# One ring of seven PSUM banks for scores, maxima and row transposes, and a maximum pass that runs five slots less ahead

## The chip, the cores and the metric

The kernel runs on one core of one Trainium2 chip. Its engines work side by side, each through its own instruction list: TensorE (PE, with its weight loads shown apart as PEld), VectorE (DVE), ScalarE (ACT), GpSimd (POOL) and SyncE (SP, which issues the DMAs). They wait for each other through semaphores. The metric is the device time of one execution in microseconds, the median of several runs.

## The reference

A block of one attention layer and one gated feed-forward branch on the same normalised input, for x of shape 2 x 1024 x 512 in f32:

```
xn = layernorm(x)
q, k, v = split(clip(xn @ w_qkv.T, -8, 8));  q = layernorm(q)*q_w + q_b;  k = layernorm(k)*k_w + k_b
scores = (q . k) / 4 + slope[h] * (j - i)      32 heads of 16 dims, only j <= i
s = softmax(scores) @ v @ w_out.T
g = silu(xn @ W.T + bias + sum of 8 LoRA branches)
out = x + s * g
```

Two batches times 32 heads make 64 pairs; four heads of one batch make a "quad", so there are 16 quads.

## The kernel before

It has three stages: `project_stage` (all projections, norms and the gate's input, about the first 230 us of the trace), `attend_stage` (230 to 775 us) and `combine_stage` (the output projection, to the end). The change touches the attention stage.

**Two passes over the scores.** For each quad the kernel first computes scores with queries on the partitions and takes each row's maximum (the *maxima*: TensorE at line 989, mask matmuls at 975, VectorE's TENSOR_REDUCE at 1125). Then it computes the scores again with keys on the partitions and takes the exponential (the *exponents*: TensorE at line 1011, ScalarE at 938 or 940). The negated maxima get into the second product as two extra contraction rows of qT. To get there they travel: VectorE splits them in a high and a low part (1131 to 1138, function `split`), TensorE transposes them to rows (`turn_rows`, 1036), ScalarE copies the rows out of PSUM (`copy_rows`, 907), and SP sends them with four 4 KB DMAs into qT (`send_rows`, 837; semaphores `m_in`). Query columns 0 to 511 of a quad (c=0) and 512 to 1023 (c=1) travel apart. GpSimd masks the diagonal blocks of the probabilities (895), TensorE multiplies them with the values (`apply_v`, 1028), ScalarE copies the sums (`take_output`, 917), TensorE turns them back (`turn_output`, 1044) and VectorE normalises them (`normalise`, 1145 and 1148).

**Slots and units.** The maxima of a quad are 19 *slots*: six for c=0 (table MAX0), thirteen for c=1 (MAX1). A slot takes two PSUM banks, g=0 and g=1 (two of the four heads each; their two matmuls use different halves of the array's rows and run side by side). The exponents of a quad are 12 *units*, u=0 to 7 for c=1 and u=8 to 11 for c=0, each a block of 128 keys by up to 512 queries. A unit of more than 256 queries has two pairs of banks, a smaller one has one.

**The order.** TensorE's list is written out by hand in `step(n, ...)`. A step holds units 0 to 7 of quad n and units 8 to 11 of quad n+1; `SPREAD` deals 20 slots (19 of maxima, one for `turn_output`) over the units by width, so that a unit reads: exponents, a slot, `apply_v` of the unit two before, exponents, a slot. Step FIRST (n=-1) has only units 8 to 11, the steps 0 to 11 stand in a loop of three, 12 to 14 are written out, and LAST (n=15) has only units 0 to 7. Which maxima a slot computes is shifted against the units: 9 slots of quad 0 (`HEAD_R`) are done ahead of step FIRST, and the last slots are dealt in step 14, of which only ten are left.

**PSUM.** Eight banks: the exponents have a ring of two slots of two banks (`ering`, banks 2 to 5), the maxima and the output turns a ring of three single banks (`rring`, banks 0, 1 and 6), and bank 7 sums the values. A maxima bank is written again three maxima banks later (`free`), an exponent slot two exponent slots later, after ScalarE's one instruction over both of its banks:

```
pe.wait_ge(red_done, 2 * slot + g - RRING + 1)        # maxima, RRING = 3
pe.wait_ge(exp_done, exp_base(n, left) + use - ERING + 1)   # exponents, ERING = 2
```

**SP's list at the start of the stage** is: stores of the last q and k tiles, constant rows (`load_rows`, semaphore `ones_in`, waited for before step FIRST), load of quad 1, more stores, the c=0 rows of quad 0, load of quad 2, the 1 MB of w_out, and then the steps. In a step it sends the c=1 rows of quad n+1 (transposed at u=8), loads quad n+3 (16 DMAs, some 1.9 MB), and sends the c=0 rows of quad n+2 (transposed at u=11).

Of the kernel before, what the change touches and what calls it, by code (L numbers as in the profile page):

```python
# [12 lines left out]
P = 128  # L13
# [57 lines left out]
def unit_slots(u):  # L71

    return 2 if unit_cols(u)[1] > CW // 2 else 1
# [6 lines left out]
def diag_before(u):  # L80
# [4 lines left out]
MAX0 = [[(0, 0, 0), (0, 4, 1), (1, 0, 0), (1, 4, 1)], [(0, 1, 0), (1, 1, 0)],  # L85
        [(0, 2, 0)], [(1, 2, 0)], [(0, 3, 0)], [(1, 3, 0)]]
MAX1 = [[(0, 4, 0)], [(1, 4, 0)], [(0, 5, 0)], [(1, 5, 0)], [(0, 5, 1), (1, 5, 1)], [(0, 6, 0)], [(1, 6, 0)],
        [(0, 6, 1)], [(1, 6, 1)], [(0, 7, 0)], [(1, 7, 0)], [(0, 7, 1)], [(1, 7, 1)]]
N0, N1 = len(MAX0), len(MAX1)
LEAD = 3  # L90
# [7 lines left out]

R1, R0, TURN_R, NRED = N1 - LEAD, N1 - LEAD + N0, N1 + N0 - 1, N1 + N0 + 1
HEAD_R = N0 + LEAD  # L100
PRE_R = NRED - 1
# [18 lines left out]
def after_slot(r):  # L120

    return next(u for u in range(NU + 1) if u and SPREAD[2 * u - 1].stop > r)


U_ROWS1 = after_slot(R1 + 2)
U_ROWS0 = min(NU - 1, after_slot(R0 + 2))
U_TAKE1 = NU1 - 1 + LAG
U_TAKE0 = LAG - 1


FULL_E = sum(unit_slots(u) for u in range(NU)) + 2
STEP1_E = sum(unit_slots(u) for u in range(NU1))
STEP0_E = FULL_E - 2 - STEP1_E
ERING, RRING = 2, 3
FIRST, LAST = QUADS, 0


def red_base(n, left):
    if left == FIRST:
        return HEAD_R  # L140
    if left == LAST:
        return HEAD_R + PRE_R + (QUADS - 2) * NRED + R1 + 1
    return n * NRED + HEAD_R + PRE_R


def has_slot(left, r):

    if left == FIRST:
        return r != TURN_R
    return left >= 2 or r == TURN_R or (left == 1 and r < R1)  # L150


def red_use(left, r):
    return sum(has_slot(left, x) for x in range(r))


def red_bank(n, s, left, r, g):

    first = red_base(n, left) if left in (FIRST, LAST) else s * NRED + HEAD_R + PRE_R
    return (2 * (first + red_use(left, r)) + g) % RRING  # L160


assert FULL_E % ERING == 0


def exp_base(n, left):
    if left == FIRST:
        return 1
    if left == LAST:
        return 1 + 2 + STEP0_E + (QUADS - 1) * FULL_E - 1  # L170
    return n * FULL_E + 3 + STEP0_E


def has_unit(left, u):
    return left < FIRST if u < NU1 else left >= 1


def exp_use(left, u):

    rows = (left >= 1 and U_ROWS1 <= u) + (left >= 2 and U_ROWS0 <= u)  # L180
    return rows + sum(unit_slots(x) for x in range(u) if has_unit(left, x))


def exp_bank(n, left, use):
    first = exp_base(n, left) if left in (FIRST, LAST) else 3 + STEP0_E
    return (first + use) % ERING


def half_base(n, left):
    if left == FIRST:  # L190
        return 0
    return n * (FULL_E - 2) + STEP0_E


def half_use(left, u):
    return sum(unit_slots(x) for x in range(u) if has_unit(left, x))


def rows1_use(left):
    return exp_use(left, U_ROWS1) - 1 - (left >= 2 and U_ROWS0 <= U_ROWS1)  # L200


def rows0_use(left):
    return exp_use(left, U_ROWS0) - 1


assert U_ROWS0 > U_ROWS1


def build(nc, x_in, w_qkv, q_w, q_b, k_w, k_b, w_out, lora_a, lora_b, ffn_w, ffn_bias, lora_w, alibi, out):  # L210
    with ExitStack() as ctx:
# [21 lines left out]
        turner = Turner(nc, sem, sb, [bank[2], bank[3]], ident, scratch)  # L233
# [19 lines left out]
        attend_stage(nc, sem, psum, bank, turner, quad_in, qT, kT, v_all, ident, mask_q, mask_k, attn, w_out, wo_hi, wo_lo, stage)  # L253
# [121 lines left out]
def project_stage(nc, sem, bank, turner, quad_in, v_all, z_all, ident, mask_q, mask_k, qT0, kT0, ones,  # L375
                  x_in, w_qkv, q_w, q_b, k_w, k_b, lora_a, lora_b, ffn_w, ffn_bias, lora_w):
    WG = 4
    with ExitStack() as ctx:
# [53 lines left out]
        out_bank = bank[4:8]  # L432
        prep_bank = [bank[2], bank[3]] + out_bank
# [328 lines left out]
def attend_stage(nc, sem, psum, bank, turner, quad_in, qT, kT, v_all, ident, mask_q, mask_k, attn, w_out, wo_hi, wo_lo, stage):  # L762
    with ExitStack() as ctx:
# [39 lines left out]
        turn_after = {0: 0, 1: 1, 3: 2, 5: 3}  # L803

        wo_after = {1: 0, 3: 1}
# [9 lines left out]
        def slot_pieces(r):  # L815

            if r < R1:
                return 1, MAX1[LEAD + r]
            if r < R0:
                return 2, MAX0[r - R1]  # L820
            return 2, MAX1[r - R0 - (r > TURN_R)]

# [3 lines left out]
        def masked_number(n, left, u):  # L826
            return diag_before(u) - DIAG1 if left == FIRST else n * DIAG + (DIAG - DIAG1) + diag_before(u)

        with nc.Block() as block:
            @block.sync  # L830
            def _(sp):
# [15 lines left out]
                sp.wait_ge(exp_done, 1)  # L847
                send_rows(0, 0)
# [4 lines left out]
                def step(n, s, i, left):  # L853
                    if left >= 1:
                        sp.wait_ge(exp_done, exp_base(n, left) + rows1_use(left) + 1)
                        send_rows((s + 1) % BUFS, 1)
                    if BUFS <= left < FIRST:

                        sp.wait_ge(exp_done, exp_base(n, left) + exp_use(left, NU1 - 1) + unit_slots(NU1 - 1))
                        quad_in.load(sp, n + BUFS, s, qT[s], kT[s])  # L860
# [42 lines left out]
            def _(act):  # L903
# [15 lines left out]
                def step(n, s, i, left):  # L919
# [32 lines left out]
                    if left == LAST:  # L952
                        take_output(n, left, NU1 - 1, 1)
# [401 lines left out]
```

## Time and profile before

| | us |
|---|---|
| median of 3 runs | 844.28 (842.39 to 845.08) |
| the profiled execution | 839.49 |
| its span | 837.7 |
| TensorE busy in the span | 754.6 (90%) |
| VectorE busy | 576.6 (69%) |
| ScalarE busy | 417.4 (50%) |

Busy time is time with an instruction in flight. A busy TensorE is not an idle-free one: a matmul that runs alone, since the bank of its partner is not free yet, counts as busy for its whole time. Within the steady steps of the attention stage VectorE is busy for four fifths of the time. The granted clock of TensorE is 1.0 (2.4 GHz) in most of the span and 0.5 (1.2 GHz) in a stretch at the start of the attention stage.

### The profile page before, as it was taken

To read this page: it belongs to the slowest core of one execution; us is meant where nothing else is said; L and a number is where in the kernel's file an instruction comes from. 1 tells how busy PE (TensorE), PEld (TensorE's weight loads), DVE (VectorE), ACT (ScalarE), POOL (GpSimd) and SP (SyncE) were. 2 spreads that over 40 slices of the span, in tenths; PEclk is the share of its full clock that TensorE was granted. 3 is DMA by queue.
4 is the path that set the end of the run, shared out by engine and by line. 5 is a ranking of instruction groups with operands and counts; after the bars stand their busy time and mean duration, and the time that the engine had idled before them with its cause. 6 is when DMAs were issued, how large, how long until landed. Compare 5 with 4: busy or idle time off the path is not lost. (4 is left out here: it accounts for less than half of the span.)

```text
span 837.7 us, 16430 instructions
## 1 busy us (share of the span) xinstructions
PE 754.6 (90%) x5261; PEld 451.0 (54%) x5261; DVE 576.6 (69%) x1083; ACT 417.4 (50%) x586; POOL 152.6 (18%) x247
## 2 busy tenths in 40 slices
PE   2899999999968989989989889889989889889898
PEld 2688888888844444444444444444444444433686
DVE  1666666566567678778788777788688778751475
ACT  2213333333330556656566656656556566578332
POOL 3002112212230111211211212202112212211220
PEclk9899999999975699999999999999999999999899
DMA  9403233224739225625616625517517427000244
GB/s 293 160 26 118 96 102 125 88 90 130 163 91 197 66 34 65 97 34 64 89 30 72 80 39 72 76 31 84 72 24 95 62 36 96 3 2 1 88 163 150
DMA packets 44738, 71.24 MB, mean 85 GB/s; under 512 B 10372, under 2 KB 27988, under 8 KB 44652
## 3 DMA queue, kind: packets, MB, share of 16 engines
q1 hardware_dynamic: 44636, 67.60, 41.7%
q0 software_dynamic: 64, 3.15, 0.9%
q8 instruction: 22, 0.36, 0.2%
q14 instruction: 16, 0.13, 0.1%
HBM read 47.46 MB, written 24.12 MB: 85 GB/s over the span
## 5 line engine op out<-in xcount | busy, mean ns | idle before, releaser
L1125 DVE TENSOR_REDUCE top<-psum 128x1 f32<-128x512 f32 (+3 forms) x608 | 370.0, 657 | 93.2 <-PE psum L989 57.1
L938 ACT ACTIVATE prob<-psum 128x1024 f32<-128x1024 f32 (+1 forms) x256 | 244.8, 971 | 178.9 <-PE psum L1011 177.8
L989 PE MATMUL psum<-kT,qT 60*128 60x512 f32 (+3 forms) x768 | 200.2, 416 | 33.8 <-DVE top L1125 29.4
L1028 PE MATMUL psum<-prob,vq 128*32 128x512 f32 (+3 forms) x1536 | 169.0, 512 | 4.9 <-ACT oT L917 3.7
L1011 PE MATMUL psum<-qT,kT 63*128 63x512 f32 (+3 forms) x768 | 151.5, 411 | 12.1 <-ACT prob L938 9.7
L895 POOL TENSOR_SCALAR_AFFINE_SELECT prob<-prob 128x512 f32<-128x512 f32 x128 | 80.5, 634 | 440.5 <-ACT prob L938 213.2
L989 PEld LDWEIGHTS psum<-kT,qT 60*128 60x128 f32 x768 | 105.8, 196 | 94.0 <-DVE top L1125 73.7
L1011 PEld LDWEIGHTS psum<-qT,kT 63*128 63x128 f32 x768 | 73.3, 192 | 136.7 <-ACT prob L938 91.9
L975 PE MATMUL psum<-mask_k,mask_q 64*128 64x128 bf16 (+1 forms) x704 | 96.3, 275 | 6.7 <-DVE top L1125 4.6
L302 POOL TENSOR_TENSOR part<-full,part 128x512 fp32r<-128x512 f32 x32 | 41.2, 1289 | 190.8 <-ACT part L298 190.6
L615 PE MATMUL psum<-wt_hi,xT_hi 128*128 128x512 f32 x256 | 73.1, 407 | 1.3 <-DVE wt_lo L698 1.3
L615 PE MATMUL psum<-wt_hi,xT_lo 128*128 128x512 f32 x256 | 68.9, 391 | 0.0
L615 PE MATMUL psum<-wt_lo,xT_hi 128*128 128x512 f32 x256 | 68.6, 390 | 0.0
L295 ACT ACTIVATE full<-psum,ln 128x256 f32<-128x256 f32 x64 | 32.6, 560 | 50.7 <-PE psum L284 36.6
L940 ACT ACTIVATE prob<-psum 128x512 f32<-128x512 f32 x64 | 51.7, 808 | 5.3 <-PE psum L1011 5.3
L615 PEld LDWEIGHTS psum<-wt_lo,xT_hi 128*128 128x128 f32 x256 | 48.1, 188 | 10.6
L615 PEld LDWEIGHTS psum<-wt_hi,xT_lo 128*128 128x128 f32 x256 | 48.0, 188 | 10.3
L975 PEld LDWEIGHTS psum<-mask_k,mask_q 64*128 64x128 bf16 x704 | 31.1, 97 | 39.0 <-issue 20.9
L1028 PEld LDWEIGHTS psum<-prob,vq 128*32 128x32 f32 x1536 | 30.7, 109 | 36.9 <-POOL prob L895 12.7
L615 PEld LDWEIGHTS psum<-wt_hi,xT_hi 128*128 128x128 f32 x256 | 44.8, 189 | 8.3 <-DVE wt_lo L698 1.3
L735 DVE TENSOR_SCALAR qk<-psum 128x512 f32<-128x512 f32 x32 | 22.1, 692 | 31.0 <-PE psum L615 31.0
L545 ACT ACTIVATE sd<-mv,eps 128x1 f32<-128x1 f32 x16 | 4.7, 295 | 57.7 <-DVE mv L678 57.7
(89 smaller groups left out, 568.2 us busy)
## 6 DMA issues: line engine op xcount, KB each, us to landing
kT<-k_scratch SPq DMA_DIRECT2D x96, 128.0 KB
qT<-q_scratch SPq DMA_DIRECT2D x96, 128.0 KB
q_scratch<-part SPq DMA_DIRECT2D x32, 256.0 KB, 2.2
k_scratch<-part SPq DMA_DIRECT2D x32, 256.0 KB, 2.2
xt<-_attn_hidden_states_dram SPq DMA_DIRECT2D x16, 256.0 KB, 2.7
xc<-_attn_hidden_states_dram SPq DMA_DIRECT2D x16, 256.0 KB, 2.7
out_dram<-y SPq DMA_DIRECT2D x16, 256.0 KB, 2.0
kT<-alibi_scratch SPq DMA_DIRECT2D x32, 96.0 KB
```

What stands on the lines that cost most here:

```text
L295: act.activation(self.full[par][:, x, :], self.qk_bank[par][:, x * 2 * P:(x + 1) * 2 * P], ACT.Identity, bias=self.ln[:, 2 * i + 1, c:c + ...
L302: pool.tensor_tensor(self.part[1][par][:, :, :], self.full[par][:, :, :], self.part[0][par][:, :, :].bitcast(F32), ALU.subtract).then_inc( ...
L615: mm = pe.matmul(out_bank[which], a[t % 2][:, c, :], w[:, c, wcols], start=(j == 0 and c == 0), stop=(j == 2 and c == DC - 1))
L735: v.tensor_scalar(pair[:, i, t % 2, :], out_bank[i], -CLIP, CLIP, ALU.max, ALU.min).then_inc(qk_clip, 1)
L895: pool.affine_select(out=prob[u % NPROB][:, :, 0:P], in_=prob[u % NPROB][:, :, 0:P], compare_op=ALU.is_ge, fill=0.0, base=0, pattern=[[0, ...
L938: act.activation(prob[u % NPROB][:, 2 * j:2 * j + 2, 0:w], src[:, :, 0:w], ACT.Exp).then_inc(exp_done, 1)
L940: act.activation(prob[u % NPROB][:, :, 0:w].rearrange("r (p g) w -> r p g w", p=2), src[:, :, 0:2 * w].rearrange("r g (p w) -> r p g w", p ...
L975: return pe.matmul(dst, mask_q[j][rows, P * g:P * (g + 1)], src, start=start, stop=stop)
L989: mm = pe.matmul(rring[banks[g]][:, x * w:(x + 1) * w], qT[s][rows, p, qb * P:(qb + 1) * P], kT[s][rows, p, kc * CW:kc * CW + w], start=no ...
L1011: mm = pe.matmul(dst[:, g, k * w:(k + 1) * w], kT[s][rows, p, kb * P:(kb + 1) * P], qT[s][rows, p, q0:q0 + w], start=True, stop=True)
L1028: mm = pe.matmul(out_t[32 * h:32 * h + 32, q0 - CW * c:q0 - CW * c + w], vq[s][:, kb, h, :], prob[u % NPROB][:, h, 0:w], start=(u == first ...
L1125: v.tensor_reduce(dst, src, AX.X, ALU.max).then_inc(red_done, 1)
```

## The change

The two rings become one ring of seven single banks (0 to 6), which all users share in the order of TensorE's list: every bank of an exponent pair, of a maxima slot, of a row transpose (one bank) and of `turn_output` has a *place* in a step (82 places, rounded up to 84), its bank is the place modulo 7, and before a write TensorE waits for the reader of the place seven before (`bank_free`). ScalarE reads each bank of an exponent pair with an instruction of its own, 128x512 where it was 128x1024, and so each has its own count in `exp_done`.

The table of maxima is one list of 19 (MAX). Its shift against the units is five slots less: 4 slots ahead of step FIRST (HEAD) where there were 9, and 15 of quad 15 in step 14 where there were 10. With this the rows move: those of c=0 are transposed at u=3 of the step in whose u=8 they are needed (before: at u=11 of the step ahead of it), those of c=1 at u=9 (before: u=8), needed at u=0 of the next step. In SP's list the c=0 rows of quad 0 now stand behind the load of quad 2 and w_out, in step FIRST; in a step both sends stand ahead of the load. Step FIRST gets an output turn of the identity, the two turns of w_out become slots 0 and 1 of step LAST.

```diff
-MAX0 = [[(0, 0, 0), (0, 4, 1), (1, 0, 0), (1, 4, 1)], [(0, 1, 0), (1, 1, 0)],
...
-LEAD = 3
...
+HEAD = 4
+TURN_R, NRED = 18, NMAX + 1
...
+def slot_at(r):
+
+    i = HEAD + r - (r > TURN_R)
+    return 1 + i // NMAX, i % NMAX
...
+RING = 7
...
+def places():
...
+        for j in range(2):
+            if j < unit_pairs(u):
+                exp_at[u, j] = at
+                for g in range(2):
+                    owner[at] = ("exp", n_exp)
+                    at, n_exp = at + 1, n_exp + 1
+            for r in SPREAD[2 * u + j]:
+                red_at[r] = at
+                for g in range(2):
+                    owner[at] = ("red", 2 * r + g)
+                    at += 1
...
+PLACES = -(-len(OWNER) // RING) * RING
...
-        ering = [psum[:, 2 + 2 * i:4 + 2 * i, :] for i in range(ERING)]
-        rring = [bank[0], bank[1], bank[6]]
-        out_t = bank[7]
+        ring, out_t = bank[0:RING], bank[RING]
...
-                sp.wait_ge(exp_done, 1)
-                send_rows(0, 0)
+                if HEAD_ROWS:
+                    sp.wait_ge(exp_done, 1)
+                    send_rows(0, 0)
                 quad_in.load(sp, 2, 2, qT[2], kT[2])
...
+                    for c in sorted(range(2), key=lambda c: ROWS_U[c]):
+                        if has_rows(left, c):
+                            sp.wait_ge(exp_done, exp_number(n, left, ROWS_AT[c]) + 1)
+                            send_rows((s + ROWS_Q[c]) % BUFS, c)
                     if BUFS <= left < FIRST:
...
-                                if ns == 2:
-                                    act.activation(prob[u % NPROB][:, 2 * j:2 * j + 2, 0:w], src[:, :, 0:w], ACT.Exp).then_inc(exp_done, 1)
...
+                                    if np == 2:
+                                        act.activation(prob[u % NPROB][:, 2 * j + g, 0:w], src[:, 0:w], ACT.Exp).then_inc(exp_done, 1)
...
+                def bank_free(n, left, at):
+
+                    back, of = at - RING, left
...
+                    if kind == "exp":
+                        pe.wait_ge(exp_done, exp_base(before, of) + count(of, "exp", back) + 1)
+                    else:
+                        pe.wait_ge(red_done, 2 * red_base(before, of) + count(of, "red", back) + 1)
```

(HEAD_ROWS is 0, ROWS_U is [3, 9], ROWS_Q is [1, 1].)

What TensorE waits for within a step: first unit 2 of a step in the loop, before. Lines 1011 are the exponents, 989 the maxima, 1028 the values; exp_done is counted by ScalarE, red_done by VectorE.

```order
L1007 REGISTER_ALU
L1011 MATMUL psum<-qT,kT 128x512 [waits exp_done]
L1011 MATMUL psum<-qT,kT 128x512
L968 ISA
L989 MATMUL psum<-kT,qT 128x512 [waits red_done]
L968 REGISTER_ALU
L989 MATMUL psum<-kT,qT 128x512 [waits red_done]
L1022 ISA
L1028 MATMUL psum<-prob,vq 32x512 [waits exp_done,o_taken]
```

The same place in the changed kernel; there 1059 are the exponents, 1038 the maxima and 1076 the values.

```order
L1010 REGISTER_ALU
L1059 MATMUL psum<-qT,kT 128x512 [waits exp_done]
L1012 REGISTER_ALU
L1059 MATMUL psum<-qT,kT 128x512 [waits red_done]
L1012 REGISTER_ALU
L1038 MATMUL psum<-kT,qT 128x512 [waits red_done]
L1010 REGISTER_ALU
L1038 MATMUL psum<-kT,qT 128x512 [waits exp_done]
L1070 ISA
L1076 MATMUL psum<-prob,vq 32x512 [waits exp_done,o_taken]
```

The order of the matmuls is as it was; each of the four banks has its own wait now, and two of them wait for the other reader: an exponent bank for VectorE, a maxima bank for ScalarE.

At the start of the attention stage TensorE's list before reads as follows (284 turns the last q and k tiles, 1036 transposes the c=0 rows of quad 0; the row that waits for ones_in is the first of step FIRST).

```order
L284 MATMUL psum<-ident,qk 128x128 [waits qk_full,qk_norm]
L284 MATMUL psum<-ident,qk 128x128 x3
L989 MATMUL psum<-kT,qT 128x512 [waits red_done] x6
L1036 MATMUL psum<-ident,mcol 32x128 [waits m_cols0,qk_full]
L989 MATMUL psum<-kT,qT 128x512 [waits red_done,ones_in]
L989 MATMUL psum<-kT,qT 128x512 [waits red_done]
```

And in the changed kernel (316 turns the tiles, 1038 and 1024 are the maxima and their masks, 1082 transposes the rows).

```order
L316 MATMUL psum<-ident,qk 128x128 [waits qk_full,qk_norm]
L316 MATMUL psum<-ident,qk 128x128 x3
L1038 MATMUL psum<-kT,qT 128x512 [waits red_done,ones_in,qk_full]
L1038 MATMUL psum<-kT,qT 128x512 [waits red_done]
L1024 MATMUL psum<-mask_k,mask_q 128x128 x4
L1038 MATMUL psum<-kT,qT 128x512
L1038 MATMUL psum<-kT,qT 128x512 [waits red_done]
L1024 MATMUL psum<-mask_k,mask_q 128x128 x4
L1038 MATMUL psum<-kT,qT 128x512 [waits red_done] x6
L1082 MATMUL psum<-ident,mcol 32x128 [waits m_cols0,red_done]
```

The wait for the constant rows stood behind nine slots and the first row transpose, and stands behind four slots now; the transpose came to stand five slots behind it.

SP's list in the same stretch, before: 311 stores k, 837 sends maxima rows, 343 and 348 load a quad.

```order
L311 DMA k_scratch<-part_1 128x2x256 [waits qk_hi]
L311 DMA k_scratch<-part_1 128x2x256 [waits qk_lo]
L837 DMA qT<-mrow 2x4x128 [waits exp_done]
L837 DMA qT<-mrow 2x4x128 x3
L343 DMA kT<-alibi_scratch 12x2x1024
L348 DMA kT<-k_scratch 16x2x1024 x3
```

In the changed kernel, the end of the load of quad 2 and what follows it (375 and 380 load a quad, 877 loads w_out, 862 sends rows).

```order
L375 DMA qT<-alibi_scratch 12x2x1024
L380 DMA qT<-q_scratch 16x2x1024 x3
L877 DMA qk<-in_L_attn_w_out_dram 128x4x512 [waits qk_stored1,qk_stored0]
L862 DMA qT<-mrow 2x4x128 [waits exp_done]
L862 DMA qT<-mrow 2x4x128 x3
```

The first send of rows was ahead of the load of quad 2 and of w_out, and is behind both now.

## Rows read from the trace of the kernel before

**Rows 1.** Waits over the span: total us, times, longest us.

```profile
PEld psum L1011 <- ACT prob L938: 91.9, 137, 1.0
PEld psum L989 <- DVE top L1125: 73.7, 127, 1.8
...
PE psum L989 <- DVE top L1125: 29.4, 82, 1.5
...
PE psum L1011 <- ACT prob L938: 9.7, 17, 0.7
```

**Rows 2.** Windows, one step, units 0-8 and 9-11: busy PE, PEld, DVE, ACT, POOL, clock, DMA.

```profile
698.87:724.57 25.70, 22.79 (x199) 10.76 (x201) 21.01 (x38) 15.28 (x18) 3.73 (x6) 1.00 0.39 47
724.57:730.37 5.80, 5.59 (x53) 2.73 (x51) 4.18 (x10) 4.13 (x7) 1.86 (x3) 1.00 0.01 1
```

**Rows 3.** Timeline of TensorE, unit 5 of that step: start us, us, idle before.

```profile
710.13 0.39 PE L989 MATMUL psum<-kT,qT 60*128 60x512 f32 x2
710.37 0.34 PE L1011 MATMUL psum<-qT,kT 63*128 63x384 f32 x2
710.54 0.39 PE L989 MATMUL psum<-kT,qT 60*128 60x512 f32 x1
711.31 0.50 PE L989 MATMUL psum<-kT,qT 60*128 60x512 f32 x1 [0.38 <-DVE top L1125]
...
711.86 0.64 PE L1028 MATMUL psum<-prob,vq 128*32 128x256 f32 x8
```

**Rows 4.** Timeline of VectorE in that step.

```profile
699.23 2.48 DVE L1125 TENSOR_REDUCE top<-psum 128x1 f32<-128x512 f32 x4 [0.42 <-PE psum L989]
702.39 3.68 DVE L1125 TENSOR_REDUCE top<-psum 128x2 f32<-128x512 f32 x6 [0.68 <-PE psum L989]
...
714.61 0.17 DVE L1131 TENSOR_TENSOR top<-top 128x16 f32<-128x16 f32 x1
...
715.12 1.28 DVE L1125 TENSOR_REDUCE top<-psum 128x4 f32<-128x512 f32 x2
...
720.05 1.02 DVE L1125 TENSOR_REDUCE top<-psum 128x1 f32<-128x384 f32 x2 [0.54 <-PE psum L975]
```

**Rows 5.** Groups by line and shape, 300 to 765 us: busy us, mean ns.

```profile
L938 ACT ACTIVATE prob<-psum 128x1024 f32<-128x1024 f32 x177 | 180.5, 1024 | 140.4 <-PE psum L1011 139.3
...
L940 ACT ACTIVATE prob<-psum 128x512 f32<-128x512 f32 x30 | 17.8, 594 | 0.0
```

**Rows 6.** Timeline of the start of the attention stage.

```profile
248.36 0.80 PE L989 MATMUL psum<-kT,qT 60*128 60x512 f32 x2 [2.55 <-DMA kT<-low_k]
...
266.46 0.38 SPq L851 DMA_DIRECT2D qk<-in_L_attn_w_out_dram  x1
...
270.53 0.79 PE L1011 MATMUL psum<-qT,kT 63*128 63x512 f32 x2
...
282.27 0.63 PE L1011 MATMUL psum<-qT,kT 63*128 63x512 f32 x2
```

**Rows 7.** DMAs issued in 265 to 275 us: count, KB, us to landing.

```profile
qk<-in_L_attn_w_out_dram SPq DMA_DIRECT2D x1, 1024.0 KB, 14.1
```

**Rows 8.** Windows of that start; the last two numbers are DMA share and GB/s.

```profile
248.30:270.50 22.20, 18.44 (x75) 9.73 (x75) 16.41 (x30) 0.00 (x0) 0.00 (x0) 0.50 1.05 197
270.50:282.30 11.80, 10.73 (x54) 5.36 (x54) 6.15 (x12) 5.70 (x8) 1.90 (x3) 0.50 0.65 145
...
280.00:282.00 2.00, 1.63 (x14) 1.03 (x16) 0.00 (x0) 1.18 (x3) 0.63 (x1) 0.50 0.01 2
```

**Rows 9.** Timeline of TensorE, ScalarE and SP: the c=1 rows of one step.

```profile
528.11 0.28 PE L1036 MATMUL psum<-ident,mcol 128*32 128x128 f32 x1
...
528.93 0.25 ACT L907 ACTIVATE mrow<-psum 32x128 f32<-32x128 f32 x1
...
529.20 2.57 SPq L837 DMA_DIRECT2D qT<-mrow  x4
```

**Rows 10.** The page, DMA issues over the span: count, KB each, us to landing.

```profile
q_scratch<-part SPq DMA_DIRECT2D x32, 256.0 KB, 2.2
```

More of the change, by code:

```diff
@@ new lines, with has_rows, has_place @@
+EXP_AT, ROWS_AT, RED_AT, OWNER, FULL_E = places()
+PLACES = -(-len(OWNER) // RING) * RING
+FULL_X = FULL_E - 2
+def has_rows(left, c):
+    return ROWS_Q[c] <= left
+def has_place(left, at):
+    if at not in OWNER:
+        return False
+    kind, number = OWNER[at]
+    if kind == "red":
+        return has_slot(left, number // 2)
+    if at in ROWS_AT.values():
+        return has_rows(left, 0 if ROWS_AT[0] == at else 1)
+    return has_unit(left, max(u for (u, j), first in EXP_AT.items() if first <= at))
@@ L138, in red_base, with count, exp_base @@
+def count(left, kind, at=PLACES):
+    return sum(OWNER[x][0] == kind for x in range(at) if has_place(left, x))
+def exp_base(n, left):
+    if left == FIRST:
+        return HEAD_ROWS
+    if left == LAST:
+        return HEAD_ROWS + count(FIRST, "exp") + (QUADS - 2) * FULL_E + count(1, "exp") + FULL_E - count(2, "exp")
+    return n * FULL_E + HEAD_ROWS + count(FIRST, "exp")
 def red_base(n, left):
     if left == FIRST:
-        return HEAD_R
+        return HEAD
     if left == LAST:
-        return HEAD_R + PRE_R + (QUADS - 2) * NRED + R1 + 1
@@ L143, in red_base @@
[L143 to L171, printed above, removed]
@@ L174, in has_unit @@
[L174 to L189, printed above, removed]
+        return HEAD + (QUADS - 1) * NRED + count(1, "red") // 2
+    return (n + 1) * NRED + HEAD
@@ L190, in half_base, with unit_base, pairs_before @@
+def unit_base(n, left):
     if left == FIRST:
         return 0
[L192 to L207, printed above, removed]
+    return n * (FULL_X // 2) + sum(unit_pairs(u) for u in range(NU1, NU))
+def pairs_before(left, u):
+    return sum(unit_pairs(x) for x in range(u) if has_unit(left, x))
@@ L210, in build @@
+assert count(BUFS, "exp") == FULL_E == count(2, "exp") and count(2, "red") == 2 * NRED
+assert all(has_place(FIRST, at) for at in range(PLACES - 2 * RING, PLACES) if at in OWNER)
 def build(nc, x_in, w_qkv, q_w, q_b, k_w, k_b, w_out, lora_a, lora_b, ffn_w, ffn_bias, lora_w, alibi, out):
@@ L917, in take_output, with take_weights @@
                     act.activation(oT[c][:, :], out_t[:, :], ACT.Copy).then_inc(o_taken, 1)
+                def take_weights(n, left, slots):
+                    for r in slots:
+                        for x in range(2):
+                            if left == LAST and r in WO_SLOTS:
+                                act.wait_ge(red_out[x], red_base(n, left) + r + 1)
+                                act.activation(wo_hi[:, 2 * r + x, :], ring[(RED_AT[r] + x) % RING], ACT.Copy).then_inc(wo_hi_done, 1)
@@ new lines, in step @@
+                        slot = red_base(n, left) + count(left, "red", RED_AT[r]) // 2
+                        banks = [ring[(RED_AT[r] + g) % RING] for g in range(2)]
+                        if r == TURN_R:
+                            if left == FIRST:
+                                for c in range(2):
+                                    v.wait_ge(red_out[c], slot + 1)
+                                    v.memset(inv[:, 4 * c:4 * c + 4, :], 0.0).then_inc(red_done, 1)
+                            else:
+                                normalise(n, slot, banks)
+                        elif left == LAST:
+                            for x in range(2):
+                                dc = 2 * r + x
+                                v.wait_ge(wo_hi_done, dc + 1)
+                                v.tensor_tensor(wo_lo[:, dc, :], banks[x], wo_hi[:, dc, :].bitcast(F32), ALU.subtract).then_inc(red_done, 1)
+                        else:
+                            quad, k = slot_at(r)
+                            reduce(slot, banks, n + quad, k)
```

275 lines of the change are left out of this document (137 added, 138 removed), and 3 rows, old and new, of the table MAX.

## The prediction

> **What bounds the kernel now.** The change touches only the attention stage, so I read that stage alone, starting with the waits. Two lines top TensorE's list there: its weight loads for the exponents wait 91.9 us for ScalarE, those for the maxima 73.7 us for VectorE [rows 1]. A weight load may wait in the shadow of a matmul that is still streaming; what counts is the matmuls' own waits, and these are the other way round: 29.4 us for VectorE, 9.7 us for ScalarE [rows 1]. So the maxima's banks are the first suspect.
>
> Next, the windows of one steady step. It takes 25.70 us for units 0 to 8 and 5.80 us for units 9 to 11, together 31.5 us; in the first part TensorE has something in flight for 22.79 us and VectorE for 21.01 us, ScalarE for 15.28 us [rows 2]. Neither of the first two is full, which is how two engines look that wait for each other in turn.
>
> The timeline shows how. In unit 5 the first maxima slot is begun at 710.13 and TensorE goes on to the exponents at 710.37, 0.24 us later. The next slot is begun at 710.54 with one matmul only; its partner waits for VectorE until 711.31, and the values follow at 711.86: 1.32 us for a slot that could take 0.24 [rows 3]. Of these 1.1 us only 0.38 are shown as idle, since a lone matmul counts as busy; the idle column understates the loss. The reason is the ring of three: the second bank of a slot needs the first bank of the slot just before it read, and two slots with only exponents between them come 0.41 us apart (710.13 to 710.54), where VectorE needs 1.28 us for one [rows 3, 4].
>
> **The change, part by part.** Its own time is 839.49 us for a span of 837.7; the three runs have their median at 844.28, 4.8 us above. I work out a difference and take it from the median.
>
> *The ring.* Order and matmuls stay; what changes is which reader must be done. In the regular pattern (two exponent banks, two maxima banks) the place seven back of a slot's first bank is the second bank of the slot two before, as now. The second bank of a slot falls on an exponent bank, and the wait for the first bank of the slot just before moves one exponent pair on, to that pair's second bank. So TensorE may run one maxima bank further ahead; exponents keep their distance of two pairs. The stalls of the kind in [rows 3] then turn into a queue ahead of VectorE, and VectorE's own work sets the pace in units 0 to 8. That work, in the new deal of slots: it starts 0.36 us into the window (699.23) [rows 2, 4]; the last slot of the step before is a 384-wide one, 1.02 us, then slot 0, 1.28 us. Slot 1 comes too late for it (the place is like the 0.68 us idle at 702.39 [rows 4]; I take 0.5). Slots 1 to 15 are 13 of 1.28 and 2 of 1.02 us, 18.7 us. Two splits: three small instructions from 714.61 to 715.12, 0.5 us each, 1.0 us [rows 4]. Sum: 0.36 + 1.02 + 1.28 + 0.5 + 18.7 + 1.0 = 22.9 us. There the second exponent bank of unit 9 is let go (it needs the second bank of slot 15); units 9 to 11 hold only three slots, and keep their 5.8 us. A step takes 28.7 us, 2.8 less. Bounds: VectorE's busy time of a step, 21.01 + 4.18 = 25.2 us [rows 2], is the floor (6.3 less); with no relief it is 31.5, and above it only by the rival below. I take 28.7. The fourteen full steps (0 to 13) give 14 x 2.8 = 39 us.
>
> *ScalarE's halves.* 512 columns take 594 ns, 1024 take 1024 [rows 5]: a pair costs 2 x 594 - 1024 = 164 ns more, 20 pairs 3.3 us per step. ScalarE goes from 15.28 + 4.13 = 19.4 to 22.7 us, still below 28.7, so VectorE's pace hides it. Uncovered, it would be the third rival.
> The Trainium skill speaks against this edit: Perfetto Trace Analysis, Optimizing Scalar/DVE Operations, names some 51 ns of overhead per ScalarE instruction on PSUM and advises larger operations where the engine is saturated. By its figure a step would gain 20 x 0.051 = 1.0 us of ScalarE work (an estimate from that page), by the trace's durations 3.3; by neither is ScalarE the fullest engine.
>
> *The head.* Five slots ahead of step FIRST go, but they gain nothing: after the nine slots TensorE still stood 2.55 us for the constant rows, until 248.36 [rows 6]. Four slots only make that wait longer; step FIRST starts at 248.4 as now. It has the same fourteen slots ahead of unit 8 as now, and got there at 270.53 [rows 6].
>
> *The c=0 rows of quad 0.* Unit 8 of step FIRST needs them. Before, they were sent ahead of the load of quad 2; now they stand in SP's queue behind that load and w_out. The queue is full there: DMA share 1.05 over 248 to 270 us [rows 8]; w_out, issued at 266.46, landed 14.1 us later, at 280.6 [rows 6, 7], and from 280 on the DMA share is 0.01 [rows 8]. The same bytes are ahead, so the rows land at about 280.6, and unit 8 starts there instead of at 270.53: 10.0 us late. Behind this wait stands all of TensorE's list, so nothing fills it. Units 8 to 11 then take their 11.74 us (270.53 to 282.27) as before; TensorE was busy for 10.73 of 11.80 us at a clock of 0.50, the 1.2 GHz level [rows 6, 8], and I expect that clock to stay, since TensorE is idle in the wait. Cost: 10 us. Bounds: 0, if the rows overtake; 11, if the wait also spoils what follows.
>
> *Rows in the steady steps.* The c=1 rows are transposed at unit 9, 5.8 us ahead of their use instead of about ten. Their chain: transpose at 528.11, copied by 529.18, four DMAs issued until 531.77 [rows 9], and 2.2 us to landing from the row of the stores [rows 10], as no row shows these 4 KB ones: 5.9 us, of which 0.54 is ScalarE being busy with exponents (528.39 to 528.93). It just fits; I count 0, and up to 0.5 per step in the range. The c=0 rows have units 3 to 7, some 13 us, and may queue behind the load issued at unit 9; DMA is busy for 0.39 of units 0 to 8 [rows 2], so the queue has room for both: 0.
>
> *The end.* Step 14 gets five more slots, at VectorE's pace but with stalls gone, and step LAST, with ScalarE's 13 pairs at 0.164 us, loses up to 2: I count 0 for both together.
>
> Sum: -39 + 10 = -29 us. The execution: 839.5 - 29 = 810; the median: 844.3 - 29 = **815 us**.
>
> **The rivals.**
>
> *The rows overtake at the start.* Then no 10 us: 844.3 - 39 = 805. For it: the rows are 4 KB pieces, so a few of the 16 engines carry them. Against it: the full queue above, which leaves no engine idle before 276 or so.
> The Trainium skill has this as a rule: DMA: Bandwidth & Descriptors, Queues, rings and completion order, says that a copy may use fewer than 16 rings and that completion is not first-in, first-out per issuing engine. By it alone the rows could land 2.2 us after their issue at about 269, and the cost would be near 1 us. The share of 1.05 says that the rings in use were loaded too.
>
> *VectorE isn't fed back to back.* Between two slots with values and exponents between them TensorE needs longer than VectorE's 1.28 us; if its lead is not enough, about 0.25 us are lost at each of seven such places per step: 28.7 + 1.6 = 30.3 us, a gain of 1.2 x 14 = 17, and 844.3 - 17 + 10 = 837. For it: VectorE's waits for TensorE, 0.5 to 0.7 us long, stand all through [rows 4]. Against: they follow from the stalls of the ring of three.
>
> *The exponents become the pace (slower).* The 137 waits of weight loads for ScalarE [rows 1] are nine per step. If they are real and each pair now ends 0.164 us later, a step loses 9 x 0.164 = 1.5 us, and what the maxima gain is lost behind the shared ring, where a late exponent bank now also holds a maxima bank: 31.5 + 1.5 = 33.0 us, 844.3 + 21 + 10 = 875. From 30.8 us per step on (31.5 less 10/14) the kernel is slower. For it: the longest sum of the list of waits. Against: only 9.7 us of matmul idleness come from it, and ScalarE is the emptiest of the three.
>
> **How the numbers follow.** Chances: forecast 0.55, overtaking 0.10, badly fed 0.17, exponents 0.13, and 0.05 for ends that cancel. A measurement of this kernel tells 0.3%, 2.5 us, from no change. Faster: 0.55 + 0.10 + 0.17 = 0.82; same 0.05; slower 0.13. The forecast's own range: steps of 27.7 to 30.0 us (-53 to -21) with a start of 8 to 11 us gives 799 to 833. The badly fed case at 837 and the overtaking one at 805 lie close, so the range is 798 to 840; the slower rival is left out.
>
> **What would show it.** Right: the steady step near 28.7 us; VectorE busy for nearly all of units 0 to 8, with TensorE's waits on it spread over exponents too; unit 8 of step FIRST standing for some 10 us with w_out landing just ahead; exponents of 128x512 at about 594 ns, twice as many. Wrong: a step of 30 us or more (which engine is idle in units 0 to 8 tells which rival), no wait ahead of unit 8, or a wait ahead of unit 0 of each step, which would be the c=1 rows.

## The result, and the profile after

The changed kernel takes 814.9 us (median of 4 runs, 813.3 to 816.48) against 844.68 for the kernel before (842.39 to 846.68, 4 runs): a ratio of 0.9648, 95% interval 0.9617 to 0.968. The predicted 815 and the range 798 to 840 hold it. The profiled execution took 814.7 us for a span of 812.9, so the spans differ by 24.8 us; where in the program they part is worked out from the times at which four kinds of instruction start in both traces: the last of the project stage, the first exponents of step 0, the output turn of each step, and the last of all.

| stretch | predicted, us | measured, us |
|---|---|---|
| project stage | 0 | +1.2 |
| attention stage up to the first exponents of step 0 | +10 | +10.6 |
| steps 0 to 13, up to the turn of the last of them | -39 | -38.8 |
| step 14 and LAST | 0 | +2.9 |
| combine stage | 0 | -0.7 |
| span | -29 | -24.8 |

The table looks like a hit in its two large terms. Both owe part of that to accident, as the rows show. First the steady step of the changed kernel in the windows of [rows 2] (units 0 to 8, units 9 to 11); then, from the start, the stretch in which TensorE stands ahead of unit 8 and the one of units 8 to 11 behind it (window, length, busy PE, PEld, DVE, ACT, POOL, clock, DMA share, GB/s):

```profile
499.03:522.11 23.08, 22.83 (x194) 11.16 (x191) 21.24 (x39) 16.55 (x35) 3.73 (x6) 1.00 0.59 70
522.11:528.29 6.18, 6.07 (x58) 3.02 (x57) 3.70 (x9) 4.08 (x11) 1.90 (x3) 1.00 0.30 62
266.20:284.50 18.30, 0.04 (x2) 0.00 (x0) 1.36 (x3) 0.00 (x0) 0.00 (x0) 0.50 0.92 195
284.50:294.10 9.60, 9.43 (x74) 5.31 (x74) 5.47 (x13) 5.30 (x13) 1.67 (x3) 0.76 0.01 3
```

The step is 29.26 us, not 28.7: units 0 to 8 take 23.08 us where the sum said 22.9, units 9 to 11 take 6.18 where it let them keep 5.80. TensorE has something in flight for all but 0.36 us of the step; VectorE is the one with room. Its timeline in that step, with the rows that stand behind its two longest idle stretches, beside [rows 4]:

```profile
499.12 1.02 DVE L1176 TENSOR_REDUCE top<-psum 128x1 f32<-128x384 f32 x2
...
503.99 6.13 DVE L1176 TENSOR_REDUCE top<-psum 128x1 f32<-128x512 f32 x10
...
524.53 1.02 DVE L1176 TENSOR_REDUCE top<-psum 128x1 f32<-128x384 f32 x2 [1.01 <-PE psum L1024]
526.66 0.26 DVE L1196 RECIPROCAL inv<-psum 128x16 f32<-128x16 f32 x1 [1.11 <-PE psum L1095]
```

Ten reduces stand back to back (second row), so the queue ahead of VectorE is there; but in units 9 to 11 it is idle for 1.01 and 1.11 us (the last two rows), waiting for TensorE. In units 0 to 8 it waits for TensorE four times, 0.21 to 0.54 us.

The waits that answer to [rows 1] (total us, times, longest):

```profile
PEld psum L1059 <- ACT prob L969: 73.4, 112, 0.8
PEld psum L1038 <- DVE top L1176: 31.2, 76, 1.3
PEld psum L1059 <- DVE top L1176: 26.5, 45, 0.8
...
PE psum L1059 <- DMA qT<-mrow: 18.3, 1, 18.3
...
PE psum L1038 <- DVE top L1176: 4.1, 10, 0.8
```

The matmuls' own wait for VectorE, 29.4 us before, is 4.1, and exponents now wait for VectorE too, as a shared ring makes them. The wait for the DMA of qT is the new one at the start, and the only one of the attention stage for such rows. The group of the exponents over the whole span, against the 1024 and 594 ns of [rows 5]:

```profile
L969 ACT ACTIVATE prob<-psum 128x512 f32<-128x512 f32 (+1 forms) x512 | 258.1, 578 | 136.2 <-PE psum L1059 135.5
```

Its mean mixes two widths; the 384 of 128x512 alone take 605 ns. And the start, which answers to [rows 6]:

```profile
269.76 0.39 SPq L877 DMA_DIRECT2D qk<-in_L_attn_w_out_dram  x1
270.20 2.67 SPq L862 DMA_DIRECT2D qT<-mrow  x4
...
284.52 0.80 PE L1059 MATMUL psum<-qT,kT 63*128 63x512 f32 x2 [18.28 <-DMA qT<-mrow]
294.10 0.57 PE L1059 MATMUL psum<-qT,kT 63*128 63x512 f32 x2
```

TensorE came to unit 8 at 266.2, stood 18.28 us, and went on when the rows had landed, 14.3 us after their first DMA was issued and behind w_out.

What the step's table entry hides is a gain that has nothing to do with banks. In the kernel before, the 13 intervals from one output turn to the next take 31.45 to 31.50 us, but four of them 32.94 to 32.97. Two neighbours of either kind, and one interval of the changed kernel behind them (same columns):

```profile
376.07:409.01 32.94, 29.95 (x248) 14.11 (x247) 25.22 (x47) 19.65 (x24) 5.61 (x9) 0.95 0.51 68
409.01:440.48 31.47, 28.42 (x248) 13.52 (x246) 25.21 (x47) 19.55 (x24) 5.58 (x9) 1.00 0.45 57
```

```profile
408.93:438.19 29.26, 28.91 (x248) 14.19 (x246) 24.94 (x47) 20.63 (x44) 5.63 (x9) 1.00 0.52 68
```

In each of the four the granted clock was 0.5 (1.2 GHz) for one stretch of 3.4 us, which cost 1.5 us. The changed kernel has no such stretch in its steady steps; why they are gone was not tested. So 13 intervals gave 13 x 2.21 = 28.7 us by the ring and the shift and 6.0 us by the clock (and 0.3 by two shorter last ones). The other 3.8 us of the 38.8 come from step 0 up to its turn, 30.88 us before and 27.04 after: more than a step's 2.21, and here too the clock differs, 0.93 in that stretch before and 1.00 after.

### The profile page after: what moved, and what is told of

The parts are those of the page before. It is cut to its first block and busy times, and to the rows that moved or that the text cites. A ratio compares the mean times of both kernels' runs of the same rounds, so it can differ in the third digit from the quotient of the medians.

```text
span 812.9 us, 16730 instructions
## 1 busy us (share of the span) xinstructions
PE 744.3 (92%) x5263; PEld 452.4 (56%) x5263; DVE 571.2 (70%) x1085; ACT 435.0 (54%) x906; POOL 153.3 (19%) x247
## 5 line engine op out<-in xcount | busy, mean ns | idle before, releaser
L1176 DVE TENSOR_REDUCE top<-psum 128x1 f32<-128x512 f32 (+3 forms) x608 | 360.5, 655 | 73.5 <-PE psum L1024 55.4
L969 ACT ACTIVATE prob<-psum 128x512 f32<-128x512 f32 (+1 forms) x512 | 258.1, 578 | 136.2 <-PE psum L1059 135.5
L1038 PE MATMUL psum<-kT,qT 60*128 60x512 f32 (+3 forms) x768 | 176.9, 414 | 17.1 <-issue 10.7
L1059 PE MATMUL psum<-qT,kT 63*128 63x512 f32 (+3 forms) x768 | 162.6, 415 | 21.1 <-DMA qT<-mrow 18.3
L1076 PE MATMUL psum<-prob,vq 128*32 128x512 f32 (+3 forms) x1536 | 163.7, 498 | 3.7 <-POOL prob L919 1.3
L1059 PEld LDWEIGHTS psum<-qT,kT 63*128 63x128 f32 x768 | 77.3, 185 | 145.0 <-ACT prob L969 73.4
L1038 PEld LDWEIGHTS psum<-kT,qT 60*128 60x128 f32 x768 | 92.6, 193 | 69.6 <-DVE top L1176 31.2
L1024 PE MATMUL psum<-mask_k,mask_q 64*128 64x128 bf16 (+1 forms) x704 | 79.3, 273 | 1.2 <-PEq L488 1.2
L971 ACT ACTIVATE prob<-psum 128x512 f32<-128x512 f32 (+1 forms) x128 | 56.0, 493 | 18.1 <-PE psum L1059 17.9
L1024 PEld LDWEIGHTS psum<-mask_k,mask_q 64*128 64x128 bf16 x704 | 28.2, 97 | 27.5 <-issue 22.3
```

The costliest lines, as they stand in the source:

```text
L969: act.activation(prob[u % NPROB][:, 2 * j + g, 0:w], src[:, 0:w], ACT.Exp).then_inc(exp_done, 1)
L971: act.activation(prob[u % NPROB][:, g:QH:2, 0:w], src[:, 0:2 * w].rearrange("r (p w) -> r p w", p=2), ACT.Exp).then_inc(exp_done, 1)
L1024: return pe.matmul(dst, mask_q[j][rows, P * g:P * (g + 1)], src, start=start, stop=stop)
L1038: mm = pe.matmul(banks[g][:, x * w:(x + 1) * w], qT[s][rows, p, qb * P:(qb + 1) * P], kT[s][rows, p, kc * CW:kc * CW + w], start=not sever ...
L1059: mm = pe.matmul(ring[(at + g) % RING][:, k * w:(k + 1) * w], kT[s][rows, p, kb * P:(kb + 1) * P], qT[s][rows, p, q0:q0 + w], start=True, ...
L1076: mm = pe.matmul(out_t[32 * h:32 * h + 32, q0 - CW * c:q0 - CW * c + w], vq[s][:, kb, h, :], prob[u % NPROB][:, h, 0:w], start=(u == first ...
```

## The experiments

The theory to begin with was the prediction's: the ring takes the stalls away and VectorE then paces the step, the shift costs only at the start. Rivals: the shift does something to the step; the order of one shared ring shortens the step, and not the distance of seven places that it allows. (Both kernels use seven banks here, before as pools of four and three.)

**One part alone: the ring, with the old shift.**

```
-HEAD = 4
+HEAD = 9
-turn_after = {0: 0, 1: 1, 2: 2, 3: 3}
+turn_after = {0: 0, 1: 1, 3: 2, 5: 3}
 (and a step's load stands between its two sends of rows, as before)
```

> The ring of seven alone, with the old lead of the maxima: 9 slots ahead of step FIRST, 10 in step 14, the c=0 rows of quad 0 sent ahead of the load of quad 2 (c=1 rows go at unit 7). My theory: the ring brings all of the gain and the shorter lead only costs. Steady step 29.3 us as in the changed kernel; unit 8 of step FIRST starts as early as before the change (no wait of 18 us for the rows' DMA), which gives back some 7 us at the start and 3 at the end: 815 - 10 = 805 us. Rival: the shorter lead is what makes the step short (the rows' waits lie better); then the step is near 31 us and the time 835 or more.

Measured: 814.46 us, the changed kernel's time and 9 more than expected. But ten of its intervals took 27.9 us, 1.36 less than the changed kernel's, and three took 37 to 39. In each of the three, at the turn of the loop of three steps, TensorE stands without a releaser (timeline; then the window of the first of them):

```profile
370.36 0.50 PE L1044 MATMUL psum<-kT,qT 60*128 60x512 f32 x2
379.63 0.91 PE L1065 MATMUL psum<-qT,kT 63*128 63x512 f32 x2 [8.78 <-issue]
```

```profile
370.80:379.60 8.80, 0.06 (x2) 0.00 (x0) 1.29 (x2) 0.39 (x1) 1.22 (x2) 0.75 0.74 102
```

The clock fell to 0.5 in each, for 10 to 14 us. The queues differ too: the one of the kind "instruction" moved 49 packets in this run and 22 in the changed kernel (first e1, then the changed kernel):

```profile
q8 instruction: 49, 0.80, 0.5%
```

```profile
q8 instruction: 22, 0.36, 0.2%
```

In the changed kernel none of them lies between 371 and 648 us, in e1 they go on through every pass of the loop. That suggests that TensorE's code for the loop was loaded anew in each pass; the next two runs test it.

**The same code elsewhere.** In the built program the loop has 1,487 TensorE instructions in both kernels (a matmul and its weight load counted as two; the trace records 1,775 per pass); in e1 it begins 39 instructions further on, since more is written out ahead of it. Two runs move it by waits on a count that was reached long before: e1's by 187 instructions, the changed kernel's by just the 39.

```
+for _ in range(374):          # e5; 78 in e6, on the changed kernel
+    pe.wait_ge(loaded[0], LOADS)
 pe.wait_ge(turner.qk_full, ...)
```

> The ring of seven with the old shift (as in e1), and 374 waits on a long reached count put on TensorE ahead of the loop, where TensorE waits for rows anyway; two of them make one instruction, so that all later code of TensorE lies 187 instructions further on. What is at issue are e1's three steps of 37 to 39 us beside ten of 27.9: in each TensorE stands 7.6 to 9.1 us at the turn of the loop of three quads without a releaser, and the DMA queue of the kind instruction moves packets all through the loop, where the changed kernel has none between 370 and 647 us. Theory A (the loop's code no longer stays loaded, which depends on where it begins): with the shift the packets end after the first pass, all steps take 27.9 to 28.3, three times some 10 us go: 785 us, 781 to 790. Rival B (the quad's loads, which stand at the same time on the queue, or a stall of another kind at the turn): the stalls stay, 812 to 820.

> The changed kernel, with 78 waits on a long reached count on TensorE ahead of the loop (39 instructions), so that its loop begins and ends at the same instruction numbers as in e1. Nothing else is changed. Theory A (the place of the loop's code decides on the stalls at the turn): packets of the kind instruction all through the loop and three stalls of 7 to 9 us with the half clock behind them: 840 us, 832 to 850. Rival B (the place is of no account): 813 to 818, as the changed kernel.

Measured: e5 791.83 us (788.51 to 792.3, ratio 0.9375, 0.9346 to 0.9404), all steady intervals 27.7 to 27.9, 23 packets; e6 831.36 us (ratio 0.983, 0.9781 to 0.9879), 50 packets and three intervals of 33.3 to 33.7 with a stall like this one:

```profile
388.06 0.92 PE L1059 MATMUL psum<-qT,kT 63*128 63x512 f32 x2 [2.86 <-issue]
```

Only TensorE's list was changed, and the packets came and went with it. Theory A held in both directions, with a size smaller than expected in e6 (stalls of 2.8 to 3.2 us instead of 7 to 9, and a time just under the expected range) and with a price in e5 that the expectation had not counted: TensorE stood 19.84 us at the 187 instructions, some 106 ns each. In e1 it had stood 5.66 us in the same place for other things, so it came to the second quad's maxima 14.3 us later (262.63 instead of 248.32). Thirty-nine instructions that do nothing took back half of the change's gain.

**The start: rows first.**

```
-quad_in.load(sp, 2, 2, ...); turner.stored(sp, TILES); sp.dma_start(wo_raw, w_out)   # ahead of step FIRST
+step FIRST: send_rows(c=0), load of quad 2, send_rows(c=1), then stored and w_out
```

> The changed kernel with SP's list at the start in another order: c=0 rows of quad 0, load of quad 2, c=1 rows of quad 0, and only then w_out. My theory: the 18.3 us wait ahead of unit 8 is the queue ahead of these rows and nothing else; the rows then land some 4 us after they are sent, unit 8 starts near 266, unit 0 of step 0 some 15 to 18 us earlier, and the time is 798 to 801 us. Rival: the wait is due to the load of quad 1 and the stores that stand ahead of the rows in either order; then unit 8 gains at most 5 us and the time is 810 or more.

Measured: 804.89 us (ratio 0.9541, 0.951 to 0.9572), 10.0 under the changed kernel, with the same step of 29.26. TensorE's waits for rows there:

```profile
271.15 0.79 PE L1061 MATMUL psum<-qT,kT 63*128 63x512 f32 x2 [5.42 <-DMA qT<-mrow]
...
284.59 0.92 PE L1061 MATMUL psum<-qT,kT 63*128 63x512 f32 x2 [1.86 <-DMA qT<-mrow]
```

So w_out and the load of quad 2 were what the rows stood behind in SP's list: SP issued the first of them at 256.89 instead of 270.20, 13.3 us earlier. The gain is 4 to 7 us short of what was expected, since the rows still land 14.3 us after that, as they did behind w_out. Now the last stores of k stand just ahead of them, which took some 12.4 us to land.

**Six banks.**

```
-RING = 7
+RING = 6
```

> The changed kernel with a ring of six banks, one bank unused. My theory: the step is short because TensorE may run one maxima bank further ahead of VectorE; one bank less takes that away, and the step goes back to 31 us or more: 815 + 14 x 1.8 = 840 us. Rival: the order of one ring (each reader's bank given back in the order it is asked for) does it and not the depth: step 29.5, 818 us or less.

Measured: 852.15 us, ratio 1.0107 (1.0063 to 1.0151). The step is 31.35 us, before's 31.47 again. A window of nearly four steps:

```profile
408.80:534.00 125.20, 121.67 (x984) 56.45 (x981) 101.02 (x189) 82.32 (x177) 22.63 (x36) 1.00 0.46 65
```

Six shared banks do what seven in two pools did. So the order of one ring gives nothing by itself; the distance of seven places, which sharing the same seven banks opens, is the gain. (e3 has the changed kernel's shift; what that costs with six banks was not measured apart.) 12 us of the time were not expected: in two of three turns of the loop this kernel, too, stood for its code (3.69 and 2.84 us, 40 packets), although the code stands where the changed kernel has it.

**ScalarE's halves alone, in the kernel before.**

```
-act.activation(prob[...][:, 2 * j:2 * j + 2, 0:w], src[:, :, 0:w], ACT.Exp).then_inc(exp_done, 1)
+two activations, one for each bank; the second counts
```

> The kernel before with each exponent pair read by two ScalarE instructions, one a bank, and the pair given back after the second, as the only edit. My theory: ScalarE has room, 0.164 us more per pair are hidden: 844.7 us, within 3. Rival (the exponents are the pace): nine waits per step end 0.164 us later, 14 x 1.5 = 21 us more, 866 us; half of that if only half of these waits count.

Measured: 848.69 us, ratio 1.0055 (1.002 to 1.0091), so 4.1 us, one more than the margin of the theory: 0.19 per step, and two more stretches of half clock. The rival's 866 is far off. One step of it:

```profile
347.14:378.80 31.66, 28.41 (x249) 13.54 (x247) 25.21 (x47) 20.67 (x44) 5.63 (x9) 1.00 0.50 65
```

Twenty more instructions add 1.12 us to ScalarE's busy time (19.55 to 20.67), 56 ns each, and not 164: neighbouring ones overlap.

**Does VectorE pace the step?** Each reduce reads every second column (the maxima are then those of half the keys).

```
-v.tensor_reduce(dst, src, AX.X, ALU.max)
+v.tensor_reduce(dst, src[..., every second column], AX.X, ALU.max)
```

> The changed kernel, but VectorE takes the maxima over every second key alone, so each of its 608 reduces reads half as many columns (the softmax is then shifted by another maximum). Everything else, TensorE's work included, is as in the changed kernel. Theory A (VectorE paces the step of 29.26 us): the step falls to TensorE's own 26 to 27 us, 14 steps by 2.3 to 3.3 us, 770 to 785. Rival B (the hand-over of banks between TensorE and ScalarE, and TensorE itself, pace it): the step falls by less than 0.5 us, 808 to 816.

Measured: 805.22 us (799.15 to 810.24; a wide spread that no row explains), step 28.14. Four steps of it, then four of e10 below, which has full reduces:

```profile
408.05:520.58 112.53, 111.22 (x986) 53.50 (x984) 62.78 (x188) 82.00 (x176) 22.53 (x36) 1.00 0.57 71
```

```profile
392.60:504.63 112.03, 111.09 (x987) 54.94 (x985) 98.27 (x189) 81.87 (x176) 22.48 (x36) 1.00 0.52 71
```

Both theories missed. With VectorE at 56% the step still takes 28.1 us, TensorE being busy for 27.8 of them; a step of 26 to 27 is not to be had from VectorE. Yet 1.1 us of the 29.26 do hang on the reduces, and e10 saves about as much (1.26) with full reduces and VectorE busy for 88%. So VectorE is not the floor of 28. Whether TensorE's own work is, or its hand-over of banks with ScalarE, is not shown: in these four steps of e7 its weight loads for the exponents still wait 21.6 us for ScalarE, and a busy TensorE proves little, as the same matmuls keep it busy for 97% of a step of 31.35 us in e3 and for 27.6 us per step in e5. That the shift of the changed kernel puts some reduces where TensorE must wait for them is the reading that is left, and it is argued only.

**How far ahead?** e8 joins e5 and e2. e9 puts e8's waits where TensorE stands for weights anyway; e10 and e11 are e9 with another HEAD.

```
+for _ in range(156): pe.wait_ge(consts, 14)    # e9: ahead of the first matmul
+for _ in range(218): pe.wait_ge(consts, 14)    # e9: ahead of the layernorm gains' transposes
-for _ in range(374): pe.wait_ge(loaded[0], LOADS)
-HEAD = 9
+HEAD = 7                                       # e10; 12 in e11, with 170 in place of 218
```

> e5 with the start of e2: SyncE sends the rows of the first units before it loads quad 2, the second rows next, and w_out last. In e1 TensorE stood 4.93 us for the rows (until 285.81) with w_out issued ahead of them. Theory A (the two gains add up): e5's time less 4 to 8 us, some 778 us, 774 to 783 if e5 comes to 785. Rival B (w_out is then late at the end, or the start waits for the rows of projected queries and keys anyway): e5's time within 2 us.

> e8, but the 374 waits that move TensorE's code stand at the kernel's start, where TensorE stands 6.58 us for the first weights and 9.66 us for the layernorm gains anyway (156 ahead of the first, 218 ahead of the second), and no longer ahead of the loop, where they took 20.1 us in e8 (187 instructions; TensorE came to the second quad's maxima at 263.27, in e1 at 248.32). Theory: the waits are then hidden, the loop stays free of stalls, and some of the 15 us comes back, as far as the rows of the first quads don't take its place: 779 us, 775 to 784. Rival (TensorE then waits for the rows and the loaded queries until the same time): 787 to 791.

> e9 with HEAD = 7, so the maxima run two slots less far ahead than with 9, three more than with 4. The steady step was 29.26 us with 4 and 27.90 with 9. Theory A (the lead of the maxima sets how often TensorE waits for a bank): the step lies between, 28.2 to 28.9 us, and the time 5 to 14 us over e9. Rival B (the step of 4 comes from where the turns of the output and of the rows fall among the slots, and not from the lead): 27.9 us or less, within 3 us of e9.

> e9 with HEAD = 12, and 24 instructions fewer ahead of the loop so that its code stands where e9 has it: the maxima run three slots further ahead. Theory A (the lead sets the waits): the step falls a little below 27.9 us, 27.3 to 27.9, and the time is 0 to 8 us under e9. Rival B (27.9 is near TensorE's own time, or the places of the turns decide): the step is 27.9 us or more, and the time the same or up to 15 us over e9.

| run | HEAD | steady step, us | time, us | ratio, 95% |
|---|---|---|---|---|
| changed kernel | 4 | 29.26 | 814.9 | 0.9648 (0.9617 to 0.968) |
| e8 | 9 | 27.9 | 790.26 | 0.9356 (0.932 to 0.9392) |
| e9 | 9 | 27.9 | 785.44 | 0.9306 (0.9276 to 0.9337) |
| e10 | 7 | 28.0 | 783.86 | 0.9275 (0.9257 to 0.9293) |
| e11 | 12 | 34.1 to 38.5 | 892.98 | 1.0579 (1.0541 to 1.0617) |

e8 fell to its rival: with TensorE held up some 20 us by the waits, e5 already had no wait for rows, so there was nothing to give back. Its steps are those of e5:

```profile
402.03:513.61 111.58, 110.47 (x986) 54.20 (x984) 98.13 (x188) 82.08 (x176) 22.39 (x36) 1.00 0.56 71
```

In e9 the waits were not hidden either; the first matmul started at 14.25 instead of 6.58, and the gain was 4.8 us of the 11 expected. e10 sides with rival B in its time: between 7 and 9 the lead hardly matters, and the 1.26 us come only with 4. That the places of the turns are the reason, as that rival has it, is not shown. e11 missed altogether, by over 100 us, and shows the other end of the choice. Maxima that run further ahead need their quad earlier, and in every step TensorE stands 3.1 to 5.7 us for its load, as here:

```profile
331.98 1.03 PE L1036 MATMUL psum<-mask_k,mask_q 64*128 64x512 bf16 x3 [5.73 <-DMA qT<-q_scratch]
```

**The last one: e10 with 192 waits instead of 374**, all ahead of the layernorm gains' transposes, to give the start back.

> e10 (ring of seven, HEAD = 7, rows ahead of the load of quad 2 and of w_out), but with 192 waits (96 instructions) in place of 374, all of them where TensorE stands 9.66 us for the layernorm gains. In e9 and e10 the 156 ahead of the first matmul had put it off from 6.58 to 14.25 us, and the whole first stage with it by some 6 us. The loop's code then begins 91 instructions earlier than in e10. Theory: no packets of the kind instruction in the loop's later passes, steps of 28.0, and the 6 us come back: 778 us, 775 to 780. Rival A (this place of the code is a bad one): three stalls, 790 to 815. Rival B (the start waits for other things anyway): 782 to 785.

Measured: 804.93 us (799.12 to 808.18). The start came back (first output turn at 301.07 instead of 308.52), but rival A held: 50 packets, three intervals of 35.2 to 35.7 beside 28.0, with rows like

```profile
363.87 0.91 PE L1069 MATMUL psum<-qT,kT 63*128 63x512 f32 x2 [4.35 <-issue]
```

So e10 is the fastest kernel measured: 31 us under the changed one, 61 under the one before.

## Why the prediction came out where it did

*Ring and shift in the steady step: the stall rightly named, the pace wrong, small error in size.* "VectorE's own work sets the pace" is the step that failed. It gave 28.7 us, the trace 29.26 with VectorE busy for 24.94 of them. The sum of VectorE's work for units 0 to 8 came within 0.2 us of their time, but e7 shows that this is luck: with the reduces cut to half their columns the step falls only to 28.14. The stall of [rows 3] did go, as said (the matmuls' wait for VectorE fell from 29.4 to 4.1 us), and by the place that the forecast names, one maxima bank more of distance (e3 takes it back).

*The shift: taken as free in the steps, and it is not.* Ring with the old shift 27.9, with the new one 29.26 (e5 against the changed kernel): 14 x 1.36 = 19 us. Why 4 is bad and 7 is not was not settled; the reduces have a part in it (e7), which of them is open. "Units 9 to 11 keep their 5.8 us" missed by 0.38.

*The clock: not thought of.* 6.0 us came from four stretches of half clock that are gone. They filled most of the gap left by the step, 13 x 0.56 = 7.3 us, and step 0 gained 1 us more than the 2.8 counted for it; this is why the sum over the steps, 38.8 us, agrees with 39. That is luck.

*The start: the wait right, its size by two misses that nearly cancel.* Unit 8 was to be 10.0 us late, behind w_out and the load. It was 12.75 late against the project stage's end, as SP came to w_out 3.3 us later than before (269.76 instead of 266.46), 1.2 of it with the project stage: the last stores of k, for which w_out waits, took 11.9 us to land instead of 9.7. Units 8 to 11 then took 9.6 us instead of 11.74, since the clock was back at 1.0 for part of them and not at 0.50 as expected, and 10.6 us remained. e2 gave 10.0 back. The overtaking rival did not come true: the rows landed 14.3 us after their first issue, just behind w_out, and in e2, where w_out came later, 14.3 us again, behind the stores of k. The Trainium skill's DMA: Bandwidth & Descriptors, Queues, rings and completion order, says that completion is not first-in, first-out per issuing engine, which would allow it; neither run shows the rows ahead of what was issued before them.

*Rows in the steady steps: right at 0.* TensorE waits for such rows once in the whole span, at the start.

*ScalarE's halves: right that they are nearly hidden, too large in size.* They cost 0.19 us per step (e4, in the old pools). The 3.3 us of extra work were taken from durations, and these overlap: ScalarE is busy for 20.63 us of the changed kernel's step, not 22.7, and e4 has 56 ns per added instruction. The Trainium skill's Perfetto Trace Analysis, Optimizing Scalar/DVE Operations, names some 51 ns. With that the trace agrees; the forecast's own estimate from it, 1.0 us per step, was the better one.

*The end: too low.* Counted as 0, measured +2.9: step 14 with five more slots +1.35, LAST +1.54. The bound of 2 for LAST held.

*The rivals.* Badly fed, 30.3 us a step: the trace's 29.26 lies between it and the forecast. In kind the runs are nearer to this rival, as VectorE does wait for TensorE; but in units 0 to 8 it does so four times and not seven, and the long idle rows, up to 1.11 us, are in units 9 to 11, which it did not name. Exponents as the pace, 33.0: no. (Two sums of the forecast are slightly off, without effect: seven places of 0.25 us make 1.75 and not 1.6, and 844.3 - 21 + 11 is 834 and not 833.)

*What no rival named:* the place of the loop's code in TensorE's list. The kernel before and the changed one both had a good one; the same edit 39 instructions further on would have taken 831 us, still in the range, but for a reason that no line of the forecast held.

## What to carry to other kernels

A sum can agree with a measurement while its terms don't: compare term by term, at equal clock, before believing the mechanism. Busy time alone does not tell who sets the pace; shorten one engine's work and look at the step, as e7 does. The extra cost of splitting an instruction is read from the engine's busy time, not from the durations, which overlap. Edit one part at a time where a change has two; here the ring was worth more than the whole, and the shift took back part of it. When steps of a loop suddenly differ by 4 to 10 us and the releaser is "issue", look at the instruction packets by time before looking at the kernel's logic.

## What the runs showed of the hardware that was not expected

A loop of 1,487 TensorE instructions either stays loaded (no instruction packets after the first pass: the changed kernel, e5, e9, e10) or is loaded anew in every pass (e1, e6, e12), with TensorE standing 2.8 to 9.1 us at each turn and a stretch of half clock each time. What differs is where it begins in TensorE's list, counted in the built program: instruction 1,975, 2,201, 2,201 and 2,193 for the first four, 2,014, 2,014 and 2,102 for the others. (e2 and e7 at 1,975 and e8 and e11 at 2,201 stayed loaded too.) The packets are of 16 KB (0.80 MB in 49). Which places are good is not known from these runs; e3, with the changed kernel's place, loaded again in part (two of three turns), so the place is not all of it. Why the stall is 9 us in e1 and 3 in e6 is open as well; during the first one in e1 the data DMAs, loads and rows, took 71.5% of the 16 engines' time.

A wait on TensorE for what has long happened is not free: some 106 ns for an instruction that does nothing else (19.84 us for the 187 of e5, 20.11 us in e8).
